# Attention in head pairs: probabilities divided before the weighted sum, results transposed, residual added by TensorE

## The diff under test

The scores of two heads go out in turn, one on partitions 0 to 63 and one on 64 to 127 of TensorE's rows, and a head has four buffers in place of three. VectorE divides each head's probabilities by their sum ahead of the transposes; ScalarE now copies all turned probabilities. The weighted sum takes V as the stationary operand and the turned probabilities as the moving one, so that the result of two heads lies on 128 partitions, already transposed; VectorE copies it and the product with Wo is accumulated pair by pair. The residual enters that accumulation through a matmul with the identity, and the normalisation reads PSUM. The row maximum is negated in the reduction. The wait of two expert loads moves from the turned result to the last weighted sum.

```diff
@@ -154,12 +154,12 @@
-        qT, kT, vR, oR = (view(s6, i * 1024, sh) for i, sh in enumerate(((KD, N), (KD, N), (NT, D), (NT, D))))
+        qT, kT, vR = (view(s6, i * 1024, sh) for i, sh in enumerate(((KD, N), (KD, N), (NT, D))))
-        prob = view(s7, 0, (3 * NT, N)).rearrange("p (b t) n -> p b t n", b=3)
-        probT = view(s7, 3 * NT * N, (2 * NT, N)).rearrange("p (b t) n -> p b t n", b=2)
+        prob = view(s7, 0, (4 * NT, N)).rearrange("p (b t) n -> p b t n", b=4)
+        probT = view(s7, 4 * NT * N, (4 * NT, N)).rearrange("p (b t) n -> p b t n", b=4)
...
-            sp.wait_ge(ort_done, 2)
+            sp.wait_ge(av_done, H)
...
@@ -465,26 +464,29 @@
             def exponentials(h):
                 act.wait_ge(neg_max, h + 1)
-                if h >= 3:
-                    act.wait_ge(probt_done, h - 2)
+                if h >= 4:
+                    act.wait_ge(probt_done, h - 3)
                 for t in range(NT):
-                    ins = nc.scalar.activation(prob[:, h % 3, t, :], ps[:, h % 3, t * N:(t + 1) * N], ACT.Exp,
-                                               bias=sm[:, h % 3, t:t + 1], accum_out=attsum[:, t, h:h + 1])
+                    ins = nc.scalar.activation(prob[:, h % 4, t, :], ps[:, h % 4, t * N:(t + 1) * N], ACT.Exp,
+                                               bias=sm[:, h % 4, t:t + 1], accum_out=attsum[:, t, h:h + 1])
                 ins.then_inc(exp_done, 1)
-            exponentials(0)
-            exponentials(1)
-            for h in range(H):
-                if h % 2 == 0:
-                    act.wait_ge(probt_done, h + 1)
-                    if h >= 2:
-                        act.wait_ge(av_done, h - 1)
-                    nc.scalar.activation(probT[:, 0], ps[:, 3, :].rearrange("p (u n) -> p u n", u=NT), ACT.Copy)\
-                        .then_inc(probt_ready[0], 1)
-                if h + 2 < H:
-                    exponentials(h + 2)
-            for t in range(NT):
-                columns(oT, 0, t, ort_done, t + 1, ot_ready)
+            def turned(h):
+
+                act.wait_ge(probt_done, h + 1)
+                if h >= 4:
+                    act.wait_ge(av_done, 2 * (h // 2 - 1))
+                nc.scalar.activation(probT[:, h % 4], ps[:, 4 + h % 2, :].rearrange("p (u n) -> p u n", u=NT), ACT.Copy)\
+                    .then_inc(probt_ready, 1)
+
+            for h in range(4):
+                exponentials(h)
+            for h in range(0, H, 2):
+                turned(h)
+                turned(h + 1)
+                if h + 4 < H:
+                    exponentials(h + 4)
+                    exponentials(h + 5)
             for t in range(NT):
...
@@ -669,56 +671,78 @@
                 ins.then_inc(v_done, 1)
-            def scores(h):
-                p0, j = HD * (h % 2), h // 2
-                if h >= 3:
-                    pe.wait_ge(exp_done, h - 2)
+            def scores(p):
+
+                if p >= 2:
+                    pe.wait_ge(exp_done, 2 * (p - 1))
                 for t in range(NT):
-                    ins = mm(ps[:, h % 3, t * N:(t + 1) * N], qT[p0:p0 + HD, j, t * P:(t + 1) * P], kT[p0:p0 + HD, j, :],
-                             start=True, stop=True)
-                ins.then_inc(score_done, 1)
-
-            def weighted(h):
-
-                pe.wait_ge(probt_ready[h % 2], h // 2 + 1)
+                    for q in range(2):
+                        g = slice(q * HD, (q + 1) * HD)
+                        ins = mm(ps[:, (2 * p + q) % 4, t * N:(t + 1) * N], qT[g, p, t * P:(t + 1) * P], kT[g, p, :],
+                                 start=True, stop=True)
+                        if t == NT - 1:
+                            ins.then_inc(score_done, 1)
+
+            def turn_prob(p):
+
+                for h in (2 * p, 2 * p + 1):
+                    pe.wait_ge(prob_ready, h + 1)
+                    if h >= 2:
+                        pe.wait_ge(probt_ready, h - 1)
+                    for t in range(NT):
+                        for u in range(NT):
+                            ins = nc.tensor.transpose(ps[:, 4 + h % 2, u * N + t * P:u * N + (t + 1) * P],
+                                                      prob[:, h % 4, t, u * P:(u + 1) * P], ident[:])
+                    ins.then_inc(probt_done, 1)
+
+            def weighted(p):
+
+                pe.wait_ge(probt_ready, 2 * p + 2)
+                if p >= 2:
+                    pe.wait_ge(ot_ready, p - 1)
+                for u in range(NT):
+                    for q in range(2):
+                        h = 2 * p + q
+                        ins = mm(ps[q * HD:(q + 1) * HD, 6 + p % 2, 0:N], vR[:, u, h * HD:(h + 1) * HD], probT[:, h % 4, u, :],
+                                 start=u == 0, stop=u == NT - 1)
+                        if u == NT - 1:
+                            ins.then_inc(av_done, 1)
+
+            def attended(k):
+
+                pe.wait_ge(ot_ready, k + 1)
                 for t in range(NT):
-                    for u in range(NT):
-                        ins = mm(ps[:, 6 + t, h * HD:(h + 1) * HD], probT[:, h % 2, u, t * P:(t + 1) * P],
-                                 vR[:, u, h * HD:(h + 1) * HD], start=u == 0, stop=u == NT - 1)
-                ins.then_inc(av_done, 1)
+                    ins = mm(ps[:, t, :], oT[:, k, t * P:(t + 1) * P], Wo[:, k, :], start=False, stop=k == KD - 1)
+                    if k == KD - 1:
+                        ins.then_inc(o_done, 1)
             pe.wait_ge(qkvo_in[2], 16)
             values(0)
             pe.wait_ge(q_ready, 1)
             pe.wait_ge(k_ready, 1)
             scores(0)
-            scores(1)
             pe.wait_ge(win_ready, 1)
             values(1)
-            for h in range(H):
-                if h + 2 < H:
-                    scores(h + 2)
-                pe.wait_ge(exp_done, h + 1)
-                if h >= 2:
-                    pe.wait_ge(probt_ready[h % 2], h // 2)
-                for t in range(NT):
-                    for u in range(NT):
-                        ins = nc.tensor.transpose(ps[:, 3 + h % 2, u * N + t * P:u * N + (t + 1) * P],
-                                                  prob[:, h % 3, t, u * P:(u + 1) * P], ident[:])
-                ins.then_inc(probt_done, 1)
-                if h == 1:
-                    pe.wait_ge(v_ready, 1)
-                if h >= 1:
-                    weighted(h - 1)
-            weighted(H - 1)
+            scores(1)
+            turn_prob(0)
+            scores(2)
+            turn_prob(1)
+            pe.wait_ge(v_ready, 1)
+            weighted(0)
+            scores(3)
+            turn_prob(2)
+            weighted(1)
+            pe.wait_ge(exp_done, 6)
             pe.wait_ge(qkvo_in[3], 16)
             for t in range(NT):
-                transposes(0, oR, t, or_ready, t + 1, ort_done)
-            for t in range(NT):
-                pe.wait_ge(ot_ready, t + 1)
-                for k in range(KD):
-                    ins = mm(ps[:, 4 + t, :], oT[:, k, t * P:(t + 1) * P], Wo[:, k, :], start=k == 0, stop=k == KD - 1)
-                ins.then_inc(o_done, 1)
+                mm(ps[:, t, :], ident[:], xn[:, t, :], start=True, stop=False)
+            turn_prob(3)
+            weighted(2)
+            attended(0)
+            attended(1)
+            weighted(3)
+            attended(2)
+            attended(3)
             def group_window(out, sources, weights):
...
-            def measure(src, t):
-
-                link(V.bn_stats(stats[:, t, :], src[:, t, :]))
+            def measure_row(row, t):
+
+                link(V.bn_stats(stats[:, t, :], row))
+            def measure(src, t):
+                measure_row(src[:, t, :], t)
+
-            def normalise_affine(out, t, gain, shift):
-
-                measure(xn, t)
+            def normalise_affine(out, t, gain, shift, summed=None):
+
+                row = xn[:, t, :] if summed is None else summed
+                measure_row(row, t)
-                link(V.scalar_tensor_tensor(xn[:, t, :], xn[:, t, :], mv[:, t, 0:1], gain, ALU.subtract, ALU.mult))
+                link(V.scalar_tensor_tensor(xn[:, t, :], row, mv[:, t, 0:1], gain, ALU.subtract, ALU.mult))
...
@@ -1182,34 +1210,46 @@
             def row_max(h):
                 dve.wait_ge(score_done, h + 1)
-                link(V.tensor_reduce(sm[:, 4, :], ps[:, h % 3, :].rearrange("p (t n) -> p t n", t=NT), AX_X, ALU.max))
-                V.tensor_scalar(sm[:, h % 3, :], sm[:, 4, :], -1.0, None, ALU.mult).then_inc(neg_max, 1)
-                dve.wait_ge(neg_max, h + 1)
+                V.tensor_reduce(sm[:, h % 4, :], ps[:, h % 4, :].rearrange("p (t n) -> p t n", t=NT), AX_X, ALU.max, negate=True)\
+                    .then_inc(neg_max, 1)
+
+            def divided(h):
+                dve.wait_ge(exp_done, h + 1)
+                link(V.reciprocal(attsum[:, :, h], attsum[:, :, h]))
```

(46 more changed lines are left out.)

## The program it belongs to

```python
q = (x @ Wq + bq).reshape(b, s, H, HD)          # 256 tokens, H = 8 heads, HD = 64
k = (x @ Wk + bk).reshape(b, s, H, HD)
v = (x @ Wv + bv).reshape(b, s, H, HD)
scores = jnp.einsum('bqhd,bkhd->bhqk', q, k) / jnp.sqrt(jnp.float32(HD))
attn = jax.nn.softmax(scores, axis=-1)
o = jnp.einsum('bhqk,bkhd->bqhd', attn, v).reshape(b, s, d) @ Wo + bo
h = _layernorm(x + o, ln1_g, ln1_b)
t = h.reshape(b * s, d)
...   # top-1 routing of t to one of 8 experts
```

## Baseline

| what | number |
|---|---|
| median of 3 runs | 434.19 us |
| profiled execution, its span | 433.24 us, 431.5 us |
| TensorE busy, whole span | 392.2 us (91%) |
| VectorE, ScalarE busy, whole span | 200.4 us (46%), 73.7 us (17%) |
| 75 to 97 us (the loop over heads): TensorE, VectorE, ScalarE busy of 22.00 us | 21.43, 12.70, 10.03 us |
| 97 to 104 us (turning and Wo): TensorE, VectorE busy of 7.00 us | 6.63, 6.32 us |
| 140 to 235 us (experts): TensorE busy of 95.00 us, DMA share | 91.61 us, 0.82 |

### One profiled run, no edit

How to read it: one execution, slowest core, us unless ns; L and a number is a source line. 1 busy time by engine, 2 the same in 40 slices (tenths; PEclk the granted TensorE clock), 3 DMA queues, 4 the chain that set the end, 5 groups by cost and what they waited for, 6 DMA issues and landing times.

```text
span 431.5 us, 6647 instructions
## 1 busy us (share of the span) xinstructions
PE 392.2 (91%) x2417; PEld 203.4 (47%) x2417; DVE 200.4 (46%) x666; ACT 73.7 (17%) x156; POOL 22.9 (5%) x58
## 2 busy tenths in 40 slices
PE   5798699999677999999989989999979999999996
PEld 3445386685644434444434432343334444883343
DVE  6985536648552466555564518100143002505623
ACT  4111001531301111111011111111301000320331
POOL 2600100001100000000000000000010001101100
PEclk9899989998868999999999999999989999999898
DMA  7999700507250729997699999967600000000010
GB/s 253 390 421 430 330 2 0 197 0 281 111 196 2 292 107 401 425 412 322 222 424 433 424 421 422 372 242 290 208 0 2 0 0 0 2 0 1 2 46 4
DMA packets 16093, 87.22 MB, mean 202 GB/s; under 512 B 2081, under 2 KB 4644, under 8 KB 11698
## 3 DMA queue, kind: packets, MB, share of 16 engines
q1 hardware_dynamic: 15334, 85.01, 49.5%
q10 hardware_dynamic: 716, 1.61, 1.0%
HBM read 86.09 MB, written 0.52 MB: 201 GB/s over the span
## 4 chain that ended last, share of the span: by engine, by line
PE 77%; DVE 9%; DMA 7%; issue 3%; POOL 2%; ACT 1%; DVEq 0%; ACTq 0%
PE ps L830 11%; PE ps L797 11%; PE ps L949 6%; DMA ring<-in_experts 6%; PE ps L847 5%; PE ps L645 4%; PE ps L920 4%; PE ps L729 4%; PE ps L966 3%; PE ps L574 3%; PE ps L769 2%; PE ps L677 2%; PE ps L943 2%; PE ps L686 2%; PE ps L814 2%
## 5 line engine op out<-in xcount | busy, mean ns | idle before, releaser
L830 PE MATMUL ps<-ring,xn 128*32 128x512 f32 x480 | 55.3, 595 | 1.7 <-DMA ring<-in_experts 0.8
L797 PE MATMUL ps<-ring,pre 128*32 128x512 f32 x352 | 41.8, 614 | 4.9 <-issue 4.9
L1155 DVE TENSOR_SCALAR rowsA<-iota,key,edge_w 128x128 bf16 x162 | 37.7, 306 | 0.0
L830 PEld LDWEIGHTS ps<-ring,xn 128*32 128x32 f32 x480 | 15.7, 109 | 38.8 <-issue 34.6
L1297 DVE TENSOR_TENSOR xn<-ps,ebias 128x512 f32<-128x512 f32 x15 | 10.4, 691 | 45.6 <-PE ps L814 45.6
L847 PE MATMUL ps<-xn,xnT 128*128 128x512 f32 x60 | 29.0, 605 | 1.2 <-ACT xn L522 1.0
L949 PE MATMUL ps<-pre,ring 128*128 128x512 f32 x64 | 27.8, 592 | 0.0
L574 PE MATMUL ps<-ring 128*128 128x256 bf16 x132 | 21.4, 316 | 6.9 <-DVE ring L1061 6.7
L405 POOL TENSOR_SCALAR vpe<-mv 128x1 f32<-128x1 f32 x12 | 6.0, 503 | 372.3 <-DVE mv L1037 372.3
L797 PEld LDWEIGHTS ps<-ring,pre 128*32 128x32 f32 x352 | 12.2, 113 | 28.4 <-issue 26.5
L1161 DVE TENSOR_TENSOR rel<-ps,rel 128x256 f32 x22 | 9.2, 420 | 33.9 <-PE ps L729 33.3
(11 more groups left out here) (257 smaller groups left out, 513.0 us busy)
## 6 DMA issues: line engine op xcount, KB each, us to landing
ring<-in_experts SPq DMA_DIRECT2D x28, 2048.0 KB, 18.5
pre<-in_experts SPq DMA_DIRECT2D x4, 2048.0 KB, 9.1
pre<-in_Wqkvo SPq DMA_DIRECT2D x4, 1024.0 KB, 16.1
pre<-in_W_rel SPq DMA_DIRECT2D x1, 4096.0 KB, 35.7
ring<-in_W_f SPq DMA_DIRECT2D x2, 2048.0 KB, 11.3
pre<-in_W SPq DMA_DIRECT2D x1, 1024.0 KB, 7.0
rowsA<-in_rowsA ACTq DMA_DIRECT2D x1, 1024.0 KB, 9.7
ring<-in_W_self SPq DMA_DIRECT2D x1, 1024.0 KB, 5.2
```

Of the source, the lines that this page charges most:

```text
L797: ins = mm(ps[j * TS:(j + 1) * TS, k % 2, :], sortT[:, c, k * TS:(k + 1) * TS], w1[:, i, j * D:(j + 1) * D], start=c == 0, stop=c == KD - 1)
L830: ins = mm(ps[j * TS:(j + 1) * TS, 5, :], hidT[:, c * CG + j, :], w2[:, i, j, :], start=c == 0, stop=c == NCB - 1)
L1155: ins = V.tensor_scalar(out[:, c * PARTS + m, :], iota[:, ds(col, WIN)], key[:, ds(first + c, 1)], edge_w3[:, m, ds(first + c, 1)], ALU.is ...
```

## Expected

The prediction took TensorE to bound the attention (busy 21.43 of 22 us), with everything behind following its end. Normalisation at 109.8 instead of 103.70 us, less 1.4, gave 4.7 us net, plus 1 to 2 for the clock: 440 us, range 433 to 448.

## Timing with the edit

The kernel now needs 2.4% more time.

The changed kernel took 443.56 us (median of 4 runs, 441.74 to 446.16) against 434.12 us for the kernel before in the same runs: a ratio of 1.0239, with a 95% interval of 1.0188 to 1.0291. The ratio is taken over the fast runs alone (executions more than 1.5% above the fastest of the same kernel are left out), so that it isn't the quotient of these two medians, 1.0217. The changed kernel is slower; whether by more than 2% the interval leaves open.

What follows compares the result with a forecast made beforehand.

Steps and rivals of the forecast that it cites:

- start of the normalisation: After the attention: normalisation begins near 109.8 us instead of 103.70, because the last weighted sum and early builds end later.
- TensorE's own work shrinks, but the round trip sets the loop: Loop over heads: scores save about 3 us, weighted sums as much, but a pair takes about 6 us where it took 5.
- Gaps lower the clock, 1 to 2 us: Attention loop: TensorE idles some 2 us each turn, so matmuls behind the gaps may run slower; 1 to 2 us allowed.
- The early builds come out from behind Wo: Before the normalisation: two builds, 97.74 to 103.01 us and hidden behind Wo, now start after the last copy, near 104.5.
- Two residual passes less give back 1.4 us: At the normalisation: leaving out two residual passes gives back 1.4 us, for 4.7 us net before the clock.
- The strongest way to not slower: Attention loop: divisions and row maxima overlap TensorE better, its 6 us saved offset the late builds: 433 us; no separate chance.

## Review

### Why the prediction held in its direction and was too small

The forecast was 440 us, 433 to 448, with "within 2%" the likeliest outcome. The time was 443.56 us, inside the range and on the forecast side; the ratio is 2.39% slower, with an interval (1.88 to 2.91%) that doesn't settle on which side of 2% it lies. The mechanisms named were at work; the clock's term was too small, and the stretch behind the normalisation was missing from the sum.

**The main cause is the order of work in the loop over heads.** A pair's scores are sent only after the transposes of two pairs earlier (the fourth pair's after a weighted sum as well), the row maxima and divisions wait behind them on VectorE, and the next transposes wait for the divisions. TensorE therefore stands three times for about 2.2 us (6.6 us). With the scores sent one pair earlier, and VectorE's order following, the kernel took 436.57 us, 7.5 us less than the changed one (444.1 us on the scale of that comparison), and TensorE waited 1.4 us in that loop; VectorE had the same work to do, so that it was not the amount of that work. The second cause is that VectorE starts the two early builds only behind the last copy of the result: with one build moved ahead of that copy and one behind the normalisation as well the kernel took 429.64 us, 6.9 us less again, against 433.74 us for the kernel before.

Counted from the first scores of its own trace, 73.80 us before and 74.88 us after, the gate's result comes after 40.33 us before and after 48.81 us with the change. This loss of 8.5 us adds up as follows:

| term | forecast us | measured us, from the first scores where not said otherwise |
|---|---|---|
| start of the normalisation | 109.8 - 103.7 = 6.1, and 1 to 2 for the clock | 38.1 - 29.9 = 8.2 |
| of it the loop, up to the first tile of Wo's product | (with the line above) | 110.2 (an estimate) - 74.9 - 29.9 = 5.4, 3.1 of it by the clock |
| of it the early builds behind that | (with the line above) | 113.0 - 110.2 = 2.8 |
| normalisation of two tiles, its length | -1.4 | 5.38 - 7.94 = -2.6 (112.99 to 118.37, before 103.70 to 111.64) |
| from there to the gate's result, its length | none | 5.3 - 2.5 = 2.8 (118.37 to 123.69, before 111.64 to 114.13) |

- *TensorE's own work shrinks, but the round trip sets the loop.* Right in kind. At the full clock two heads' weighted sums took 1.08 us together, one head's 1.00 us before, and the holes, forecast at some 2 us, measured 2.2 us. The first transposes were forecast 2.5 us later and came 2.3 us later (8.08 us behind the first scores, before 5.76). The forecast had about 6 us a pair against 5; with matmuls that nobody reads in the holes, at the full clock, one of the three turns took 5.7 us, the others 4.7 and 4.2 us. The last weighted sum, forecast near 104 us, ended at 107.4 us, 2.3 us late if the 1.1 us are taken off by which this trace lags at the first scores; with the holes filled it ended near 103.2 us on the same scale. That it comes this near is partly luck: two turns were shorter than forecast, and 3.7 us of the product with Wo (102.67 to 106.30 us) stand ahead of the last weighted sum, which the sum didn't have.
- *Gaps lower the clock, 1 to 2 us.* Right in kind, too small. In the changed kernel the clock was 0.60 from 88 to 92 us, and weighted sums took 1.98 instead of 1.08 us; with the holes filled the clock stayed at 1.00 and the loop up to the last part of Wo's product was 3.1 us shorter. The Trainium skill, "TensorE: Matmul & The Clock Gate", section "HAM oscillation — how this bites in real kernels", tells of a kernel whose waits throttle TensorE over and over and advises to restructure the loop so that it stays warm; the traces here agree (0.60 with the holes; 1.00 from 80 to 104 us with the loop reordered and the builds moved), though with the reordering alone the clock still fell to 0.62 from 84 to 88 us.
- *The early builds come out from behind Wo.* Right, and their length too: forecast 5.3 us, measured 107.80 to 113.07 us, 2.8 us of it behind the first tile of Wo's product. What failed is the end of this step, that the sum stops at the start of the normalisation: TensorE idles 3.76 us (112.03 to 115.79) through builds and normalisation, its clock is 0.50 from 120 to 124 us, and the early group and the gate's product take nearly twice as long, 2.8 us more that the forecast did not have. With the builds out of the way, as the only edit to the changed kernel, the part from the start of the normalisation to the gate's result took 7.90 us instead of 10.70.
- *Two residual passes less give back 1.4 us.* The normalisation became 2.6 us shorter; the two passes took 0.69 and 0.68 us, and the rest is mostly GpSimd's shorter step, below.
- *The strongest way to not slower*, row maxima and divisions overlapping with TensorE: it did not happen in the order that the change chose, but it is what the scores sent ahead brought about (TensorE's waits in the loop fell from 6.6 to 1.4 us).

What the experts make of the delay needed no term of its own: of the idle time ahead of their second products 1.5 us ended with a load after the change and 0.8 us before, although two loads now start 32.6 instead of 25.3 us behind the first scores. The gate's landmark explains 8.5 us; the ratio gives 10.4 us (8.2 to 12.6). In the two traced executions the remaining 2 us do not appear further down: behind the gate's result the changed kernel took 316.3 us and the kernel before 317.4 us, and the spans differ by 8.5 us. The traced execution of the changed kernel was the fastest of its four (441.74 us, median 443.56), so that the choice of execution is the likelier reason; where the slower ones lose their time no trace shows.

### What to carry to other kernels

When a step is put into a chain that crosses engines (here a division between exponential and transpose), move the producer one turn further ahead at the same time; less work on the engine that was the bound is worth nothing if it then waits. Look for what was hidden behind the old bound (here two builds) and give it a new hiding place. Price a hole in TensorE by more than its length: read the granted clock behind it, up to the next stage.

### What the runs showed of the hardware

- With holes of 2.2 us between bursts of work (the first of some 2.5 us) the granted clock fell to 0.60 over 4 us (88 to 92); with the holes filled it stayed at 1.00. When it fell differed between executions: behind the second hole in the changed kernel (a pair's scores in 1.13 us at 84.35), behind the first in the run with the builds moved (2.08 us at 82.06), and behind a single hole of 1.4 us in the run with the scores sent ahead (0.62 from 84 to 88 us).
- GpSimd's 128x1 operation beside the normalisation took 0.78 us before and 0.22 us after:

```profile
113.99 0.22 POOL L404 TENSOR_SCALAR vpe<-mv 128x1 f32<-128x1 f32 x1 [60.03 <-DVE mv L1061]
```

  VectorE runs the same operation beside it, but with an operand from PSUM where both tensors were in SBUF before. The Trainium skill, "GPSIMD Engine Reference", section "Specifications", says that GpSimd shares its interface to SBUF with VectorE and contends with those of its instructions that have two SBUF inputs; the rows agree, 0.56 us a tile. In all four experiments, which keep the PSUM operand, it took 0.22 us. No run put the SBUF operand back alone.
